# Reordering ScalarE, VectorE and TensorE around the routing of a mixture-of-experts block

**Trace summary.** One profiled execution on the slowest core, in us unless ns is written; L12 is line 12 of the kernel. 1 busy time (PEld: TensorE's weight loads), 2 busy tenths in 40 slices (PEclk: granted clock), 3 DMA queues, 4 the chain that ended last, 5 costly groups with the idle time before them and its releaser, 6 DMA issues.

```text
span 672.5 us, 17589 instructions
## 1 busy us (share of the span) xinstructions
PE 600.4 (89%) x5110; PEld 459.8 (68%) x5111; DVE 380.0 (57%) x876; ACT 311.9 (46%) x508; POOL 299.5 (45%) x349
## 2 busy tenths in 40 slices
PE   0585599999999988989999799999999999999991
PEld 0574498999999867778887365566556556556551
DVE  5877569877777767877767333333333333333330
ACT  0466245666656543355555244444444444444440
POOL 8400014666676740578775034344334334334432
PEclk9977599999999689999999799999999999999996
DMA  7898657997677132599999488888888888888872
GB/s 225 258 330 251 169 164 202 221 217 189 179 203 188 32 79 48 148 272 283 298 302 290 74 142 144 134 138 136 137 137 136 137 132 141 135 135 139 138 112 39
DMA packets 249330, 114.87 MB, mean 171 GB/s; under 512 B 165056, under 2 KB 242496, under 8 KB 249296
## 3 DMA queue, kind: packets, MB, share of 16 engines
q1 hardware_dynamic: 197424, 74.89, 50.7%
q0 software_dynamic: 13344, 18.36, 16.2%
q10 hardware_dynamic: 38528, 21.18, 10.8%
HBM read 36.30 MB, written 41.77 MB: 116 GB/s over the span
## 4 chain that ended last, share of the span: by engine, by line
PE 73%; DVE 9%; DMA 8%; issue 3%; ACT 3%; POOL 1%; DVEq 0%; POOLq 0%; SPq 0%; ACTq 0%
PE ps L1391 25%; PE ps L1399 12%; PE ps L1303 12%; PE ps L1367 9%; PE ps L1379 5%; DMA out_dram<-y,slot_meta 4%; PE ps L1286 2%; PE ps L1277 2%; PE ps L1272 2%; PE ps L1236 2%; DMA xs<-in_x_dram 1%; DMA qk_split<-split 1%; DVE hid L1124 1%; DVE cmat L906 1%; PE ps L1274 1%
## 5 line engine op out<-in xcount | busy, mean ns | idle before, releaser
L1391 PE MATMUL ps<-w,slot_xt 128*128 x852 | 197.7, 382 | 4.7 <-DVE w L964 4.7
L597 POOL DMA_INDIRECT out_dram<-y,slot_meta x71 | 110.0, 1549 | 193.4 <-DMA out_dram<-y,slot_meta 145.2
L1391 PEld LDWEIGHTS ps<-w,slot_xt 128*128 128x128 f16 x852 | 83.9, 98 | 91.8 <-issue 7.6
L1124 DVE TENSOR_TENSOR hid<-act_g,ps 128x512 f32<-128x512 f32 x103 | 70.7, 687 | 131.8 <-PE ps L1391 130.0
L1399 PE MATMUL ps<-w,stage 128*128 x852 | 105.9, 275 | 3.5 <-DMA stage<-stage 3.5
L1399 PEld LDWEIGHTS ps<-w,stage 128*128 128x128 f16 x852 | 83.7, 98 | 29.1 <-issue 4.5
L1303 PE MATMUL ps<-v_ext,cmat 128*128 128x46 f32 (+1 forms) x768 | 98.0, 290 | 0.4 <-DVE hbuf L933 0.4
L769 ACT ACTIVATE stage<-hid 128x512 f16<-128x512 f32 x71 | 44.7, 630 | 107.5 <-DVE hid L1124 107.5
L1303 PEld LDWEIGHTS ps<-v_ext,cmat 128*128 128x128 f32 x768 | 92.9, 196 | 0.5 <-issue 0.4
L1367 PE MATMUL ps<-xt,shared_pieces 128*128 128x256 f16 x768 | 92.0, 278 | 0.0
L582 POOL DMA_INDIRECT slots<-xr,slot_i x64 | 70.7, 1104 | 46.8 <-DVE xr L1065 27.6
(11 more groups left out here) (184 smaller groups left out, 736.8 us busy)
## 6 DMA issues: line engine op xcount, KB each, us to landing
stage<-in_L_ffn_ew_dram SPq DMA_DIRECT2D x22, 512.0 KB, 4.7
slots<-pad_row ACTq DMA_DIRECT2D x15, 680.0 KB, 3.7
qk_split<-split ACTq DMA_DIRECT2D x16, 512.0 KB, 4.4
qs<-qk_split SPq DMA_DIRECT2D x48, 128.0 KB
ks<-qk_split SPq DMA_DIRECT2D x48, 128.0 KB
xs<-in_x_dram SPq DMA_DIRECT2D x16, 256.0 KB, 3.8
c_raw<-in_ctx_dram SPq DMA_DIRECT2D x16, 256.0 KB, 5.5
out_dram<-y SPq DMA_DIRECT2D x16, 256.0 KB, 3.5
```

The lines of the kernel that those rows point to most:

```text
L597: nc.gpsimd.indirect_dma_start(out=out, out_offset=bass.IndirectOffsetOnAxis(ap=slot_meta[:, u, E:E + 1], axis=0), in_=y[:, u % 2], in_off ...
L1124: nc.vector.tensor_tensor(hid[:], act_g[:], ps[:, 2 + p], ALU.mult).then_inc(hid_ready, 1)
L1391: last = nc.tensor.matmul(ps[:, 2 * m + p], x_t[:, D * a + P * c:D * a + P * (c + 1)], w, start=k == 0, stop=k == len(terms) - 1)
```

**Old kernel.**

| what | us |
|---|---|
| time, median of 3 runs | 674.23 (673.68 to 675.34) |
| the profiled execution's own time | 674.23 |
| its span in the trace | 672.5 |
| PE busy | 600.4 (89%) |
| VectorE (DVE) busy | 380.0 (57%) |
| ScalarE (ACT) busy | 311.9 (46%) |
| POOL busy | 299.5 (45%) |

**Reference program.**

```python
# x, ctx: [16, 256, 256]; B = 16 sequences of S = 256 rows, D = 256, NH = 8 heads, E = 8 experts, HID = 512
xn = layernorm(x)
# mLSTM cell with q = xn, k = v = ctx
ig, fg = [q k v] @ igate_w.T + b, [q k v] @ fgate_w.T + b
cs = cumsum(log_sigmoid(fg))
log_D = where(causal, cs[s] - cs[t], -inf) + ig[t];  D = exp(log_D - rowmax)
C = (q_h @ k_h.T / sqrt(32)) * D
h = (C / (max(|sum C|, exp(-rowmax)) + 1e-6)) @ v_h
x = x + tanh(g_xattn) * layernorm(h) * ln_scale
# feed-forward: shared expert for every row, and the best 2 of 8 experts
z = layernorm(x)
top2 = top_k(z @ gate_w, 2);  w = softmax over the two
swiglu(z, w1, w2, w3) = (silu(z @ w1) * (z @ w2)) @ w3
out = sum_e w[e] * swiglu(z, ew1[e], ew2[e], ew3[e]) + swiglu(z, sw1, sw2, sw3)
x = x + tanh(g_ffn) * out
```

**Modification.** It changes the order of calls on three engines, and adds one wait, on `h_ready`, ahead of the first `gate_silu` on ScalarE. On ScalarE `gate_silu(0)` comes behind `normal_rows(B - 2)`, `hid_high(0)` behind `normal_rows(B - 1)`, step 1 behind the wait for `residual_added`, and the exponential of the softmax behind step 5 instead of step 4. On VectorE all of step 0 comes behind `read_logits(EARLY_TILES)`, and the later pieces of the routing move behind later steps. On PE step 2 comes ahead of `late_logits(B - 3)`, and step 5 ahead of `ranks`.

```diff
--- before.py
+++ after.py
@@ -745,20 +745,19 @@
 
             normal_rows(B - 4, 0)
             normal_heads(B - 2, 0)
-            gate_silu(0, 0)
             normal_rows(B - 3, 1)
             normal_heads(B - 1, 1)
+            normal_rows(B - 2, 0)
+            act.wait_ge(h_ready, NH // 2 * B)
+            gate_silu(0, 0)
+            normal_rows(B - 1, 1)
             hid_high(0, 0)
-            normal_rows(B - 2, 0)
-            gate_silu(1, 1)
-            normal_rows(B - 1, 1)
-            hid_high(1, 1)
             act.wait_ge(residual_added, B)
-            for n in range(2, 5):
+            for n in range(1, 6):
                 shared_step(n, n % 2, n // 2)
             act.wait_ge(gap_ready, 1)
             nc.scalar.activation(top[:, 4], top[:, 3], ACT.Exp, scale=1.0 / W_SCALE).then_inc(gap_exp, 1)
-            for n in range(5, 12):
+            for n in range(6, 12):
                 shared_step(n, n % 2, n // 2)
             looped(act, 2, 12, TT, shared_step)
 
@@ -1162,25 +1161,24 @@
             dve.wait_ge(h_stats, B)
             head_mean_var(B - 1, 1)
             late_residual(B - 2, 0)
-            hid_product(0, 0)
             late_residual(B - 1, 1)
-            hid_low(0, 0)
             read_logits(EARLY_TILES)
+            shared_step(0, 0, 0)
             dve.wait_ge(lg_read, 1)
             first_choice(EARLY_TILES)
             shared_step(1, 1, 0)
             second_choice(EARLY_TILES)
             shared_step(2, 2, 0)
-            late_choices()
-            shared_step(3, 3, 0, routing_ranks)
-            shared_step(4, 0, 1, expert_starts)
-            shared_step(5, 1, 1, both_slots)
-            shared_step(6, 2, 1, weights)
-            shared_step(7, 3, 1, tile_experts)
-            shared_step(8, 0, 2)
-            shared_step(9, 1, 2, tile_borders)
-            for n in range(10, 13):
-                shared_step(n, n % 4, n // 4)
+            shared_step(3, 3, 0)
+            shared_step(4, 0, 1, late_choices)
+            shared_step(5, 1, 1, routing_ranks)
+            shared_step(6, 2, 1, expert_starts)
+            shared_step(7, 3, 1, both_slots)
+            shared_step(8, 0, 2, weights)
+            for n in (9, 10):
+                shared_step(n, n % 4, 2)
+            shared_step(11, 3, 2, tile_experts)
+            shared_step(12, 0, 3, tile_borders)
             for n in range(13, 16):
                 shared_step(n, n % 4, 3)
             looped(dve, 4, 16, TT, shared_step)
@@ -1429,15 +1427,16 @@
             shared_step(1, 1, 0)
             pe.wait_ge(lg_read, 1)
             late_logits(B - 4)
+            shared_step(2, 2, 0)
             late_logits(B - 3)
-            shared_step(2, 2, 0)
             shared_step(3, 3, 0)
             late_logits(B - 2)
             late_logits(B - 1)
             shared_step(4, 0, 1)
+            shared_step(5, 1, 1)
             ranks()
-            for n in range(5, 8):
-                shared_step(n, n % 4, 1)
+            shared_step(6, 2, 1)
+            shared_step(7, 3, 1)
             looped(pe, 4, 8, TT, shared_step)
```

**After the run.** Change in run time: +0.83%.

| | before | after |
|---|---|---|
| time, median of 6 runs each | 672.94 (670.57 to 675.34) | 678.33 (677.72 to 680.39) |
| the profiled execution's own time | 674.23 | 679.54 |
| its span in the trace | 672.5 | 677.8 |

The ratio is 1.0083, 95% interval 1.0055 to 1.0109: the changed kernel is slower by 0.83%, some 5.6 us. Busy time hardly moved (PE 600.4 to 596.9, VectorE 380.0 to 379.5, POOL 299.5 to 297.5), so what was added is waiting. The mean granted clock of TensorE is the same, 0.956 and 0.957.

What follows compares the result with a forecast made beforehand. VectorE was taken as the limit in the first shared steps; its moved routing delays the POOL scatter and first expert product. A delay of about 6 us stays: 674.2 plus 6.3 is 680.5 us, range 674.5 to 684.5.

Steps and rivals of the forecast that it cites:

- The scatter turns from slack into the end of the path: POOL scatter ends near 373 us instead of 363.8, transposes follow, first expert product starts near 380 instead of 373.38.
- The start of the scatter: POOL starts the scatter when VectorE has written the weights, forecast near 283 us instead of 273; before, 273.94.
- the slack: Some 2 to 4 us ahead of the transposes into slot_xt, which started at 368.52 before the change.
- the string of 64 issues: POOL's scatter in one string, 89.9 us, running from 273.94 to 363.81 before the change.
- following VectorE's queue through the shared steps: With trace durations, weights come near 283 us instead of 273; even with PE never held, near 277.
- The head: hid_high(0) behind normal_rows(B - 1) ends near 243.5 us; PE's down product of step 2 starts near 244.3, 2.8 us later.
- the tidier order behind it: The order behind the head gives back some of the 2.8 us delay of PE's step 2 down product.
- The other side: Early PE gaps close, weights come by 277 us, scatter slack covers the rest: 672 us; chance of faster 0.12.

**Why the prediction was right, and where it was off.**

The main cause of the measured slowdown: the change makes two chains late that both end at the first product of the expert tiles, and that product starts 5.8 us later (379.17 us instead of 373.38), after which PE runs to the end about as before (298.6 us instead of 299.1). One chain is the scatter of rows, whose last DMA is issued 10.6 us later, of which some 4.6 us (an estimate from the rows) was slack. The other is the shared steps with the last weight pieces (PE starts the expert tiles only when all of these are split), 4.4 us later. The first is the longer by 1.4 us and ends the wait. Either is enough for most of the loss: with nothing but the scatter held back in the old kernel, PE's wait ahead of the expert tiles grew by 5.1 us and the time by 0.61% (676.5 us against 673.77, interval 0.32 to 0.90%); with the scatter started 6 us earlier in the changed kernel, because it no longer waited for the weights, the time stayed 0.56% above the old one (677.02 us against 673.13, interval 0.33 to 0.79%), and the wait was ended by a weight piece.

- **Direction and size.** Forecast 680.5 us, 6.3 above 674.23, with a range of 674.5 to 684.5; measured 678.33, which is 5.4 above the median of 672.94 and 5.6 by the ratio. Right.
- **The scatter turns from slack into the end of the path.** Said, and right: the first expert product was forecast near 380 us and came at 379.17. The terms inside were off and partly cancelled, and that the sum came within 1 us of the product's start is luck to that extent. The start of the scatter was put near 283 us and was 285.98; the slack was put at 2 to 4 us and was some 4.6; and the string of 64 issues was taken as fixed, while from first to last issue it took 87.4 us instead of 88.9. And the last weight pieces, late by 4.4 us, are in no term of the sum: without the scatter's delay they would have made the first expert product late by about that much alone.
- **Why the scatter started later than forecast.** The step that was off is following VectorE's queue through the shared steps: it put the weights 10 us later (283 us instead of 273), and their last write came 12.0 us later (284.63 us instead of 272.59). Counted from VectorE's last division of the attention it is 12.4 us, and the traces divide it: 4.7 us is work, as two more steps now stand ahead of the weights, and 7.7 us is idle time, 17.4 us instead of 9.7. The longest of it is 2.29 us for the late high half of step 0, which the prediction had, and 1.69 and 3.31 us for up products at steps 3 and 4, where no routing work was left in the queue to fill the wait; these it did not name. The choice of the last tiles, moved behind step 4, then kept PE waiting for 2.31 us at the ranks. The start of the scatter, counted in the same way, is 2.8 us later with the new order in the head alone and 9.0 us later with the new order behind the head alone, together nearly the 12.4 us of the change.
- **The head** (what stands ahead of PE's first down product). The late high half of step 0 was forecast to hold PE's down product until about 244.3 us; it began at 243.99. But the prediction said that the tidier order behind it gives some back, and priced the whole effect by the scatter. In the sum nothing was given back: the shared steps lost another 2.4 us behind the head. PE's waits there sum to 7.48 us instead of 5.06; the longest are 2.31, 1.30, 1.20 and 1.60 us behind four pieces of routing on VectorE, where the old kernel has 1.45 and 1.88 us behind two. With the new order in the head alone the kernel took 675.65 us against 673.77, and its trace has the 2.84 us of the head and none of the 2.4. With the new order behind the head alone its trace has 2.8 us more in the shared steps and none of the head's (that stretch is 0.85 us shorter than before), but its time, 676.28 us, has an interval from 0.9998 to 1.0061 and is not told from that of before.
- **The other side.** The way to a faster kernel was that PE's early gaps close and the weights come by 277 us. Neither happened: PE's gaps grew, as said, and the weights' last write began at 284.63 us.

What of the head is due to one call is shown by the trace more than by the time: with the high half of step 0 put back ahead of the last normalisation of rows, and all else of the change kept, PE's wait fell from 4.44 to 1.85 us, and 2.55 of the 2.84 us that the head had lost since VectorE's last division came back. The time, 677.49 us or 0.71% above the old kernel, is not told from that of the change, 0.83%. The cause of the remaining wait was not run by itself.

The load of ScalarE's table for Silu is on that path now. In the old kernel it ran at 229.31 us, in a pause; in the new it stands at 237.81 us and takes 1.28 us right ahead of the first Silu, and VectorE waits 0.70 us for that Silu. The Trainium skill, ScalarE: Activation LUTs, section What ACT_TABLE_LOAD costs, has about 1283 ns for such a load, the same for every table set; the trace agrees. It adds a drain of about 1380 ns to every switch, and that this trace does not bear out: ScalarE's instruction ahead of the load ends at 237.79 us, and the Silu behind it begins at 239.10. Moving the first Silu behind other work of ScalarE moves its load along with it.

**What to carry to other kernels.**

When small work is moved to a later step on a busy engine, price what it feeds and not only where it runs: here a few microseconds of VectorE's routing feed a string of 64 DMAs of 87 us, and what its delay has beyond some 4.6 us of slack comes out at the far end. Before moving filler out of a gap, look at whether the gap belongs to a wait of that engine (then the filler was free) and whether its new place has slack (here every step from step 8 on already carried 1.2 us of weight splitting, and three pieces of the routing now stand there instead of one). And look at the second chain into the same join: when two chains are late together, mending one buys only the difference between them, here 1.4 us of 6.

**What the runs showed that was not expected.**

The length of the scatter's string depends on when it starts: from first to last issue 88.9 us when begun at 273.9, 87.4 us at 286.0, and 86.0 us at 283.1 in the kernel where only the scatter was held. Most issues take 0.96 us and a pause of 0.30; nine each in the old and in the changed kernel take more than 1.2 us, up to 2.01. Two rows of the changed kernel's timeline show one of them beside the VectorE instruction that splits a weight piece and reads two tensors:

```profile
300.31 1.22 DVE L963 SCALAR_TENSOR_TENSOR w<-stage,w 128x1024 f16<-128x1024 f32 x1
...
300.87 1.49 POOL L582 DMA_INDIRECT slots<-xr,slot_i  x1 [0.30 <-issue]
```

The other seventeen lie the same way. Each of the eighteen began while such a split ran, 0.05 to 0.64 us after its start, and ended 0.82 to 0.85 us after its end (here the split ends at 301.53 and the issue at 302.36). An issue that began ahead of a split, or within 0.02 us of its start, took 0.96 us, and a few times up to 1.14. Ahead of the last issue the time beyond 0.96 us in issues that began during a split sums to 8.9 us in the old kernel and to 7.5 us in the changed one, which is nearly all of the 1.5 us between the two strings: how long the string takes depends on how many of its issues fall behind the start of a split.

The Trainium skill, SBUF — State Buffer, section SBUF: two separate sides, says that VectorE and GpSimd share a port pair under an exclusive lock: a VectorE instruction takes it in a two-port mode, or with two inputs in SBUF but then only against a GpSimd instruction that reads SBUF, and whichever starts first holds it for its whole instruction while the other blocks. The traces agree in that the one that starts first is not delayed and the other waits for its end; that it is this lock, and in which of the two ways, no run here isolates.

The wait of 4.44 us in the head did not make the next products slower than the shorter wait of before: the down product took 2.74 us against 2.72, and the up products 3.04 against 3.19, both at a granted clock below the full one (0.52 from 240 to 247 us after; 0.68 from 240 to 244 us and 0.86 from 244 to 247 us before), where the down product takes 1.47 us at the full clock. So the loss in the head is the wait itself.
